# VectorE joins the pair weights behind block 0's pairs; placing, direct turns and lone columns go to ScalarE

## The edit

The option sum of the small tables becomes two or three additions in place of a reduction. VectorE joins both halves of the weights directly behind block 0's pairs, without turns between. ScalarE, not VectorE, places the own entries in `w12t`, copies the lone columns of block 0 into `pairs[1]`, and spreads fields 24 and 25 of block 0 too. It also spreads block 0's first fields in two parts, the first already behind the sixth F copy. The second half of the join waits for the placing of the first (they share `own_w`). TensorE runs both sums of block 0 before any transpose of `w12t`. The addition for `wz` moves behind the join, and both packs of block 0 stand ahead of block 1's first pairs.

```diff
     DIRECT = range(24, NF)
-    PARTS = [[(N_PICK, 18), (0, 7), (18, 22), (7, N_PICK), (22, 24)]] + [[(0, HALF), (HALF, 20), (20, 24)]] * (BLOCKS - 1)
+    PARTS = [[(N_PICK, 15), (15, 18), (0, 7), (18, 22), (7, N_PICK), (22, NF)]]
+    PARTS += [[(0, HALF), (HALF, 20), (20, 24)]] * (BLOCKS - 1)
...
                     if b >= 2 and f == 0:
-                        pool.wait_ge(s_diag, b - 1)
+                        pool.wait_ge(s_turned, NF * (b - 1))
+                    if b == 3 and f == 0:
+                        pool.wait_ge(s_diag, 1)
...
                 nc.scalar.copy(F[:, c, :], ring[c % RING][:, 0:FW]).then_inc(s_F, 1)
+                if c == 5:
+                    spread(0, 0)
                 if c == 11:
-                    spread(0, 0)
-                if c == 15:
                     spread(0, 1)
-                if c == 20:
+                if c == 14:
                     spread(0, 2)
-            spread(0, 3)
+                if c == 19:
+                    spread(0, 3)
             spread(0, 4)
+            spread(0, 5)
+            nc.scalar.copy(pairs[1][:, :, ALONE:ALONE + HALF], embT[0][:, :, 0:HALF]).then_inc(s_alone, 1)
...
+            def place_own(c):
+                act.wait_ge(s_set, 2)
+                act.wait_ge(s_own, c + 1)
+                slots = slice(slot_of(c, N_OWN), slot_of(c, N_OWN + SHORT))
+                nc.scalar.copy(w12t[:, slots, ALONE:ALONE + tri(SHORT)], own_w[:, 0:SHORT, 0:tri(SHORT)])
+                for l, p0, p1, slot, row in MOVES:
+                    nc.scalar.copy(w12t[:, slot_of(c, slot), row:row + p1 - p0], own_w[:, l, p0:p1])
+                for s, l in enumerate(OWN):
+                    last = nc.scalar.copy(w12t[:, slot_of(c, s), 0:tri(l + 1)], own_w[:, l, 0:tri(l + 1)])
+                last.then_inc(s_placed, 1)
...
                 keep_T(b, 0)
                 if b == 0:
-                    keep_w12(0)
+                    place_own(0)
                 else:
                     keep_y(b - 1)
                 keep_T(b, 1)
                 if b == 0:
...
+                    place_own(1)
+                    keep_w12(0)
                     keep_w12(1)
...
-                nc.vector.tensor_reduce(emb[0][:, f:f + m, :], kept[kind][:, i:i + m, :, :].rearrange(
-                    "p f o k -> p f k o"), mybir.AxisListType.X, ALU.add).then_inc(s_chosen, 1)
+                at = kept[kind][:, i:i + m, :, :]
+                nc.vector.tensor_tensor(at[:, :, 0:2, :], at[:, :, 0:2, :], at[:, :, 2:4, :], ALU.add).then_inc(s_half, 1)
+                dve.wait_ge(s_half, n + 1)
+                rows = emb[0][:, f:f + m, :]
+                last = nc.vector.tensor_tensor(rows, at[:, :, 0, :], at[:, :, 1, :], ALU.add)
+                if options == 5:
+                    last.then_inc(s_four, 1)
+                    dve.wait_ge(s_four, n - 1)
+                    last = nc.vector.tensor_tensor(rows, rows, at[:, :, 4, :], ALU.add)
+                last.then_inc(s_chosen, 1)
...
-                if f in DIRECT:
+                if b > 0 and f in DIRECT:
...
-            def join(f):
-                if f == 0:
-                    dve.wait_ge(s_F, NF)
-                    own_two(0, 0, 6)
-                elif f == 1:
-                    own_two(0, 6, HALF).then_inc(s_fold, 1)
...
+            def join(c):
+                own_two(c, 0, HALF).then_inc(s_fold, 1)
+                dve.wait_ge(s_fold, 2 * c + 1)
+                own_third(c, 1, HALF).then_inc(s_own, 1)
+                cross_two(c, 0, HALF)
+                cross_one(c).then_inc(s_fold, 1)
+                dve.wait_ge(s_fold, 2 * c + 2)
+                cross_third(c, 1, HALF).then_inc(s_w12t, 1)
...
             for f in range(0, 7):
                 multiply(0, f)
+                if f % 2:
+                    breathe()
...
             for f in range(7, HALF):
                 multiply(0, f)
-            add_alone(0)
+                breathe()
             for f in range(22, NF):
                 multiply(0, f)
+                breathe()
+            dve.wait_ge(s_set, 2)
+            dve.wait_ge(s_F, NF)
+            join(0)
+            dve.wait_ge(s_placed, 1)
+            join(1)
             dve.wait_ge(s_wz, 16)
...
                     if b == 1:
-                        join(f)
                         if f == HALF - 1:
+                            dve.wait_ge(s_T_ps, GROUPS)
                             pack(dve, nc.vector.tensor_copy, 0, 0)
+                            pack(dve, nc.vector.tensor_copy, 0, 1)
                             for j in range(HALF):
                                 multiply(b, j)
                                 if j % 2:
                                     breathe()
-                            pack(dve, nc.vector.tensor_copy, 0, 1)
...
             def turn_w12(c):
                 pe.wait_ge(s_w12t, c + 1)
+                pe.wait_ge(s_placed, c + 1)
...
                 pe.wait_ge(s_diag_act, spread_by(b + 1))
-                pe.wait_ge(s_diag, b + 1)
+                if b > 0:
+                    pe.wait_ge(s_diag, b)
                 sums(b, 0)
+                if b > 0:
+                    layer3(b - 1)
+                else:
+                    pe.wait_ge(s_alone, 1)
+                sums(b, 1)
                 if b == 0:
                     turn_w12(0)
-                else:
-                    layer3(b - 1)
-                sums(b, 1)
-                if b == 0:
                     turn_w12(1)
```

More of the change, by code:

```diff
@@ L196, in dlrm_tower @@
         s_kept = sem("s_kept")
+        s_half = sem("s_half")
+        s_four = sem("s_four")
         s_chosen = sem("s_chosen")
@@ L213, in dlrm_tower @@
         s_pairs = sem("s_pairs")
+        s_alone = sem("s_alone")
         s_fold = sem("s_fold")
+        s_own = sem("s_own")
+        s_placed = sem("s_placed")
         s_packed = sem("s_packed")
@@ L466, in turn @@
                 nc.vector.transpose(embT[b % 2][:, :, f], emb[b % 2][:, f, :]).then_inc(s_turned, 1)
-                if f in DIRECT:
+                if b > 0 and f in DIRECT:
                     if f == DIRECT[0]:
-                        if b == 0:
-                            dve.wait_ge(s_clear, 1)
-                        else:
-                            dve.wait_ge(s_T_ps, NG * b)
+                        dve.wait_ge(s_T_ps, NG * b)
                     for q in range(QUARTERS):
@@ L518, in own_third @@
                 return last
[L520 to L527, removed]
             def cross_rows(c, j, n):
```

## The computation

```python
e = stack([tbl_f[ids[:, f]] for f in range(26)], axis=1)       # 512 x 26 x 32
x1 = einsum('bik,bjk,hij->bhk', e, e, W1) + b1                   # h = 128
x2 = einsum('bik,bjk,hij->bhk', x1, e, W2) + b2                  # h = 128
z = sum(concatenate([x1, x2], axis=1), axis=-1)                  # 512 x 256
h = concatenate([z, dense_ctx], axis=1)                          # 512 x 272
h = maximum(h @ W_top1 + b_top1, 0)                              # 512
h = maximum(h @ W_top2 + b_top2, 0)                              # 256
y = h @ W_top3
```

## Where the time went without the edit

| | |
|---|---|
| time, median of 3 runs | 161.91 us (159.49 to 162.08) |
| profiled execution, its own time | 160.23 us |
| its span | 158.3 us |
| TensorE busy (matmul) | 140.4 us, 89% |
| VectorE busy | 110.5 us, 70% |
| ScalarE busy | 96.3 us, 61% |
| GpSimd busy | 93.8 us, 59% |

### One profiled run, no edit

How to read it: one execution, slowest core, us unless ns; L and a number is a source line. 1 busy time by engine, 2 the same in 40 slices (tenths; PEclk the granted TensorE clock), 3 DMA queues, 4 the chain that set the end, 5 groups by cost and what they waited for, 6 DMA issues and landing times.

```text
span 158.3 us, 3204 instructions
## 1 busy us (share of the span) xinstructions
PE 140.4 (89%) x1134; PEld 128.6 (81%) x1134; DVE 110.5 (70%) x557; ACT 96.3 (61%) x189; POOL 93.8 (59%) x100
## 2 busy tenths in 40 slices
PE   0999996809859578999999999999999999999995
PEld 0979773309859467999899999899999989999993
DVE  7483999999999999999029999605999560408000
ACT  8551799973747539256776857666695676660022
POOL 4777787777777777777777777777777200000000
PEclk9999999995999959699999999999999999999999
DMA  1999610001111001000111101011111000000000
GB/s 15 389 403 397 224 22 12 12 15 15 15 12 18 11 15 12 12 17 12 12 17 15 14 15 17 8 15 19 13 12 12 12 0 0 6 0 0 0 4 0
DMA packets 5052, 7.20 MB, mean 45 GB/s; under 512 B 1974, under 2 KB 3594, under 8 KB 4908
## 3 DMA queue, kind: packets, MB, share of 16 engines
q1 hardware_dynamic: 2060, 5.47, 9.3%
q0 software_dynamic: 2976, 1.53, 6.8%
HBM read 6.99 MB, written 0.00 MB: 44 GB/s over the span
## 4 chain that ended last, share of the span: by engine, by line
PE 58%; DVE 22%; issue 6%; ACT 5%; DMA 5%; POOL 4%
PE ring L717 24%; PE z_ps L734 20%; PE h_ps L775 5%; DVE pairs L483 4%; POOL emb L299 4%; DMA emb<-in_tbl,idx 4%; ACT diag L319 3%; PE h_ps L766 3%; DVE embT L466 3%; DVE w12t L554 2%; PE h_ps L727 2%; PE z_ps L751 2%; DVE own_w L503 2%; DVE own_w L515 1%; DVE kept L455 1%
## 5 line engine op out<-in xcount | busy, mean ns | idle before, releaser
L299 POOL DMA_INDIRECT emb<-in_tbl,idx x93 | 93.0, 1000 | 29.2 <-issue 28.0
L717 PE MATMUL ring<-diag,pairs 128*96 128x108 f32 (+1 forms) x512 | 51.7, 263 | 4.7 <-ACT diag L319 4.7
L717 PEld LDWEIGHTS ring<-diag,pairs 128*96 128x96 f32 (+1 forms) x512 | 50.4, 174 | 6.5 <-issue 5.1
L483 DVE TENSOR_TENSOR pairs<-embT 128x192 f32<-128x192 f32 (+12 forms) x104 | 36.0, 379 | 14.5 <-PE ring L717 14.0
L342 ACT COPY room_t<-ring 96x432 f32<-96x432 f32 (+1 forms) x64 | 33.1, 517 | 19.3 <-PE ring L717 19.3
L319 ACT COPY diag<-embT 32x224 f32<-32x224 f32 (+3 forms) x56 | 33.2, 593 | 1.6 <-DVE embT L466 0.7
L734 PE MATMUL z_ps<-room_t,w 124*128 124x128 f32 (+7 forms) x256 | 31.9, 285 | 0.0
L734 PEld LDWEIGHTS z_ps<-room_t,w 124*128 124x128 f32 (+7 forms) x256 | 30.8, 200 | 0.5
L466 DVE STREAM_TRANSPOSE embT<-emb 128x32 f32<-128x32 f32 x104 | 20.7, 225 | 5.1 <-DMA emb<-in_tbl,idx 4.9
L707 PE MATMUL ring<-w1f,room_t 128*128 128x352 f32 x52 | 16.4, 463 | 1.6 <-ACT F L324 1.6
L324 ACT COPY F<-ring 128x352 f32<-128x352 f32 x26 | 11.0, 457 | 8.1 <-PE ring L707 6.4
(11 more groups left out here) (68 smaller groups left out, 120.3 us busy)
## 6 DMA issues: line engine op xcount, KB each, us to landing
room_t<-in_w SPq DMA_DIRECT2D x6, 256.0 KB, 5.5
emb<-in_tbl,idx POOLq DMA_INDIRECT x93, 2.4
top<-in_top SPq DMA_DIRECT2D x1, 1026.5 KB, 12.9
w<-in_small SPq DMA_DIRECT2D x1, 896.0 KB, 5.1
w<-in_small SPq DMA_DIRECT2D x1, 640.0 KB, 6.8
wz_nat<-in_wz SPq DMA_DIRECT2D x1, 640.0 KB, 8.2
w_nat<-in_w SPq DMA_DIRECT2D x1, 352.0 KB, 3.1
room_t<-in_w SPq DMA_DIRECT2D x1, 128.0 KB, 7.4
```

The source lines that it names most:

```text
L299: nc.gpsimd.indirect_dma_start(emb[b % 2][:, f, :], None, tables[f], bass.IndirectOffsetOnAxis(ap=idx[:, b, f:f + 1], axis=0)).then_inc(s_ ...
L483: last = nc.vector.tensor_tensor(pairs[c][:, :, tri(j):tri(j + 1)], embT[b % 2][:, :, f0:f + 1], embT[b % 2][:, :, f:f + 1].to_broadcast([ ...
L717: last = nc.tensor.matmul(ring[n % RING][0:ROWS_OF[c], i * WIDE:(i + 1) * WIDE], pairs[c][:, r, :], diag[:, r, :, :], start=True, stop=True)
```

## A guess before measuring

TensorE was taken as the limit from block 1's sums on; these start 2.2 us earlier, and a fuller clock may add up to one us. 161.9 less 2.7 gives 159.2 us, range 156.2 to 161.8.

## Measured

The edit cost 1.3% of the run time.

| | before | after |
|---|---|---|
| time, median of 12 runs | 161.83 us (159.49 to 162.08) | 162.28 us (161.15 to 163.40) |
| ratio after / before | | 1.013, 95% interval 1.010 to 1.016 |
| span of the profiled execution | 158.3 us | 160.2 us |
| VectorE busy | 110.5 us | 105.2 us |
| ScalarE busy | 96.3 us | 100.2 us |

The change made the kernel slightly slower, by 1.3%; 159.2 us was forecast, with a range up to 161.8. The kernel before itself lies on two levels near 160 and 162 us, and the interval goes by its executions within 1.5% of its fastest; the plain medians stand only 0.3% apart, and the traced execution of the kernel before took 160.23 us, that of the kernel after 162.34.

A forecast was written before the change was run, and what follows sets the result against it.

The forecast's parts named there:

- The wait: Between the joins: VectorE waits about five us until ScalarE has placed the first half, behind eight copies of the first sums.
- The first step that failed: Block 0's weights: the second join, 9.1 us without placing and six turns, ends at 54.3, 2.0 us earlier.
- ScalarE's copies of the first sums: Block 0 on ScalarE: the eight copies, ended at 43.64 before, were put to end at 43.0.
- Ten placings: ScalarE behind the copies: ten placing copies at 0.2 us or slightly more, done at 45.2.
- The bare second join: VectorE: 11.5 us before, without placing (1.1) and six turns (1.2) it is 9.1.
- The second step that failed: After the join: packing begins as before, ScalarE's spread moves to about 73.4, block 1's sums start near 73.6, 2.2 us earlier.
- The clock: TensorE ahead of block 1: idle for less long, it may stay at full clock and add up to one us.
- The claim that only an earlier start of block 1 counts: From block 1's sums (75.85 before) TensorE is the limit for three equal blocks, so only an earlier start there counts.
- gathers stay ahead: Last block: GpSimd's gathers were expected to stay ahead; no size was given.
- The strongest rival named for a slower outcome: Late fifteenth field moves first spread from its gap (+1.7); placing copies at 0.4 us (+2 each half): about 164; slower 0.08.

The follow-up runs named there:

- the second set: Follow-up runs on one other chip (placing ahead of the copies; placing back on VectorE) beside the kernel before, which took 160.39 us, median of 13 runs.

## Afterwards

### Why the prediction was wrong

The main cause of the outcome (162.28 us and no gain) is one wait. The change gives ScalarE the placing of the first half of the join and puts it behind the eight copies of the first sums, while VectorE may not begin the second half before it is done, since both halves use one buffer. VectorE stood idle for 4.04 us, and the second join ended at 56.7 us, no earlier than before (56.33). With a buffer for each half the wait was gone and the kernel took 157.8 us, where the changed kernel beside it took 161.8; with one buffer and the placing moved ahead of the copies it took 157.9, on another chip, 1.8% below the kernel before beside it. Restoring the old order of sums and transposes on TensorE alone left it at 162.4. Because of the wait the join's earlier start (33.4 instead of 34.5 us) gained nothing. The forecast knew of it and still expected the second join 2.0 us earlier; its sum was wrong in the end of that join and in the path behind it.

Point by point:

- **The wait was seen.** The prediction named it and put it at about five us; it was 4.04. This part of the mechanism was right. It was shorter mainly because the join, put to begin near 31 us, began at 33.38: VectorE first waited 2.05 us for ScalarE's last F copy.
- **The first step that failed is the end of the second join, put at 54.3 us.** It came at 56.7 (56.1 in a second trace). It was the sum of three terms. ScalarE's copies of the first sums were put to end at 43.0, which means first sums near 34.6; the sums came at 36.99 and the copies ended at 45.3, 2.3 us later. Ten placings were put at 2.2 us and took 1.5, which gives 0.7 back. The bare second join was put at 9.1 and took 10.0. The last error came from taking 1.2 us off for six turns: the join of 11.5 us less 1.1 of placing less the 10.0 measured leaves 0.4 for them. A turn lasts 0.22 us by itself, but 13 in a row took 1.34 us, so neighbours overlap.
- **Why the first sums came late.** One spread did leave ScalarE's queue for the earlier gap, as assumed. But from the seventh F copy to the end of the last spread ScalarE took 19.5 us, against 19.0 before. Split spreads of 3 and 4 fields cost 1.49 and 1.72 us where one of 7 costs 2.44, two more fields are spread, and a new pause of 0.8 us waits for TensorE, which is at the option matmuls. The rest, 1.3 us, is the start of the seventh F copy (17.26 against 15.94), behind matmuls that waited for the second piece of w2; another trace of the same kernel has 0.7 us of it back. Whether the change delays that piece is open.
- **The second step that failed is the path behind the join, put at 19.3 us from its end to block 1's first sums.** It took 21.0, where the kernel before took 19.5. The prediction let VectorE's packing begin "as before" (56.50 us), since wz and twelve turns (2.2 us, measured 2.1) would use up the earlier end of the join, and still moved block 1 forward by 2.2 us with TensorE. But ScalarE can keep the second part of z only behind a spread of block 1 that waits for VectorE's turns, and these stand behind the packing. Kernel before, then kernel after:

```profile
69.13 2.46 ACT L319 COPY diag<-embT 32x224 f32<-32x224 f32 x4 [0.70 <-DVE embT L466]
71.74 0.37 ACT L350 ACTIVATE z<-z_ps,kb 128x128 f32<-128x128 f32 x1
```

```profile
70.66 2.46 ACT L328 COPY diag<-embT 32x224 f32<-32x224 f32 x4 [0.33 <-DVE embT L499]
73.64 0.37 ACT L373 ACTIVATE z<-z_ps,kb 128x128 f32<-128x128 f32 x1 [0.52 <-PE z_ps L736]
```

From the end of the second join to the start of this spread the kernel before took 12.8 us; the changed kernel took 13.95, and every changed variant in which ScalarE waited for these turns 13.95 to 14.4. From the spread's start to block 1's sums it was 6.6 us in the kernel with two buffers. So with the join ending at 54.3, as forecast, an estimate from these rows gives block 1's sums at 74.8 us, 1.0 earlier than before and not 2.2.

- **The clock was called a possible gain and fell the other way.** TensorE was on its lower level for most of 57.5 to 67 us, and the dense matmuls and the first weighing took 1.6 us longer than before. Most of this is hidden: in the lines above the spread ends at 73.12 us, and z waits 0.52 us more for TensorE. So the 1.9 us at block 1 are 0.4 from the join's end, 1.1 to 1.2 from VectorE's longer work behind it, and 0.3 to 0.4 from TensorE. With extra matmuls in TensorE's pauses the clock stayed at 2.4 GHz up to 74 us and the weighing took 3.84 us instead of 6.11, but TensorE then waited 2.3 us for VectorE's turns, and the time stayed at 162.7. The route over VectorE and the one over a cold TensorE end within about half a us of each other.
- **The claim that only an earlier start of block 1 counts was right, up to a bound.** The shift at block 1 (1.9 us) is the shift of the span. In the kernel with two buffers 4.8 us at block 1 became 3.6 in the span, because VectorE's turns of block 3 then waited for the last gathers, and its sums began 1.2 us late, at 126.80. The prediction set this aside ("gathers stay ahead"); with the placing ahead of the copies a shift of 3.7 us still came through whole (block 3's sums at 126.65), so it holds up to about there.
- **The strongest rival named for a slower outcome** was a late fifteenth field and placing copies of 0.4 us. Neither occurred: the first spread stayed in its gap and the copies were shorter than thought. The slower outcome came through the terms of the main sum and the path behind the join.

The Trainium skill, "PSUM — Partial Sum Buffer", section "Engine vs sequencer instructions", says that the queues of ScalarE and VectorE are strictly first in, first out. By that rule the placing can't pass the copies of the sums although its own input has been ready since about 37.5 us; the trace agrees, with the placing at 45.22, right behind the eighth copy.

The Trainium skill, "VectorE: DVE Perf Modes", section "The TRN2 errata — SBUF-src ops pay a fixed extra latency per instruction", gives 224 cycles plus one per element for a ScalarE copy from SBUF to SBUF; an estimate from that page is 0.21 us for 32 elements. The trace agrees for one copy: those of 2 to 45 elements lasted 0.19 to 0.23 us each. But six of them in a row took 0.78 us together, 0.13 each, since neighbours overlap, and for what a row of copies costs the queue the measurement decides.

### What to carry to other kernels

Work handed to another engine costs its place in that engine's queue, and not only its duration: here 1.5 us of copies made a 4 us wait, and with them moved ahead of eight other copies the kernel took 157.9 us instead of 161.8 (on two chips). Before moving work, write down when its input is ready, what stands ahead of it, and who may not go on until it is done; where a shared buffer makes the giver wait, give it a second buffer or place the work first. Follow each engine's own chain to the point where the next stage starts: here a faster TensorE would have met z behind VectorE's turns. And when two routes end close together, a fix of one (the clock) shows nothing until the other (the join) has moved.

### What the runs showed of the hardware

- The granted clock differs between executions of one kernel, and the time with it. The 13 runs of the kernel before in the second set had a mean clock of 0.936 to 0.978; those at 0.968 and above took 159.9 to 160.5 us, those at 0.947 and below 162.0 to 163.2. Differences of 1% between single runs of this kernel are within that. At the same mean clock of 0.968 the kernel before took 160.1 to 160.4 us there and the changed kernel 161.2 to 162.3 in its own set, so the change's loss isn't only a difference of clock.
- Pauses of 1.7 and 2.1 us, with 1.1 us of transposes between them, were followed by about 10 us at 1.2 GHz; filling them held 2.4 GHz. With two buffers the pauses were 1.7, 0.3 and 0.2 us, and the clock held too. But with the placing ahead of the copies the pauses in that stretch were 1.7 and 0.3 us as well, and the clock was at 0.50 from 56 to 59 us; so the length of these pauses alone doesn't tell what the clock will do.
- An f32 matmul of 128 columns shows as two instructions of about 0.11 us each at full clock (32 of them in 3.57 us of the chain), so that 28 extra ones cost over 6 us of TensorE.
